# Four row groups of scores side by side, and a rotation of four bank pairs, in a causal attention on one core

### What does this kernel compute?

```python
# x: (4, 512, 128), f32; 16 heads of 8
x = x + layernorm(attn(layernorm(x)))        # the first attention, causal: the change acts here
x = x + layernorm(six_local_layers(layernorm(x)))   # local attention and FFN, six layers

def attn(x):
    ...                                      # q, k, v: projections, rotary, gelu; (4, 16, 512, 8) each
    scores = jnp.einsum('bhqd,bhkd->bhqk', q, k) * scale
    scores = jnp.where(causal[None, None], -jnp.inf, scores)
    attn = jax.nn.softmax(scores, axis=-1)
    out = jnp.einsum('bhqk,bhkd->bhqd', attn, v)
    return out.transpose(0, 2, 1, 3).reshape(b, s, E) @ wo + bo
```

### What was edited?

The two rounds now take opposite pairs of row groups in the same step (`max_step`, `exp_step`), both with the same number of columns, and the second round's matmuls are issued between the first round's score matmuls and its mask matmuls. The ring grows from three pairs of banks to four. The banks that held the mixing and the turns are now slots of this ring: one ("turn") at the end of a group for the turned maxima and the mixed heads, one ("out") after step 4 for the turned output. The four mixing steps of a group stand together at its end, with the turn of the maxima after the first of them.

```diff
-A_GROUPS, A_STEPS, A_ROW = 4, 8, 9
+A_GROUPS, A_STEPS, A_ROW, OUT_AFTER = 4, 8, 9, 4
...
-        ps_r = [ctx.enter_context(nc.psum_tensor(f"ps_r{i}", [P, 512], F32)) for i in range(2)]
+        ps_rr = ctx.enter_context(nc.psum_tensor("ps_r", [P, 2, 512], F32))
+        ps_r = [ps_rr[:, 0, :], ps_rr[:, 1, :]]
...
-        a_ring = [ps_s[:, :, :], ps_z[:, 0:2, :], ps_z[:, 2:4, :]]
+        a_ring = [ps_s[:, :, :], ps_rr[:, :, :], ps_z[:, 0:2, :], ps_z[:, 2:4, :]]
...
-        for i in range(GROUPS + 1):
-            order = [("max", i, 0)] + [step for n in range(1, A_STEPS) for step in (("max", i, n), ("exp", i - 1, n - 1))] + [("exp", i - 1, A_STEPS - 1)]
-            a_plan += [step for step in order if 0 <= step[1] < GROUPS]
+        for i in range(GROUPS + 2):
+            order = [step for n in range(A_STEPS) for step in (("max", i, n), ("exp", i - 1, n), ("out", i - 2, n))]
+            a_plan += [step for step in order if 0 <= step[1] < GROUPS and (step[0] != "out" or step[2] == OUT_AFTER)]
+            a_plan += [("turn", i, 0)] if i <= GROUPS else []
 
         def ring(kind, group, n):
 
             at = a_plan.index((kind, group, n))
             return a_ring[at % len(a_ring)], a_plan[at - len(a_ring)] if at >= len(a_ring) else None
+
+        def max_step(n):
+
+            return TT - 1 - n // 2, n % 2
+
+        def exp_step(n):
+
+            return n // 2, 1 - n % 2
...
-            for i in range(GROUPS + 2):
+            for i in range(1, GROUPS + 1):
                 for n in range(A_STEPS):
-                    if n == 1 and i >= 2:
-                        act.wait_ge(a_oturned.sem, a_oturned.done(i - 3))
-                        act.wait_ge(a_mixed.sem, a_mixed.done(i - 2, TT - 1))
-                        nc.scalar.activation(a_o_feat[:, :], ps_r[0][:, :], ACT.Copy).then_inc(a_ocopied.sem, 1)
-                    if 1 <= i <= GROUPS:
-                        kt, pair = n // 2, n % 2
-                        slot, _ = ring("exp", i - 1, n)
-                        act.wait_ge(a_mixed.sem, a_mixed.done(i - 2, kt))
-                        act.wait_ge(a_lowered.sem, a_lowered.done(i - 1, n))
-                        nc.scalar.activation(a_pt[kt][:, 2 * pair:2 * pair + 2, :], slot[:, :, 0:SEQ - P * kt], ACT.Exp,
-                                             scale=float(A_HD ** -0.5)).then_inc(a_exp.sem, 1)
+                    kt, pair = exp_step(n)
+                    slot, _ = ring("exp", i - 1, n)
+                    act.wait_ge(a_mixed.sem, a_mixed.done(i - 2, kt))
+                    act.wait_ge(a_lowered.sem, a_lowered.done(i - 1, n))
+                    nc.scalar.activation(a_pt[kt][:, 2 * pair:2 * pair + 2, :], slot[:, :, 0:SEQ - P * kt], ACT.Exp,
+                                         scale=float(A_HD ** -0.5)).then_inc(a_exp.sem, 1)
+                slot, _ = ring("turn", i, 0)
+                act.wait_ge(a_oturned.sem, a_oturned.done(i - 2))
+                act.wait_ge(a_mixed.sem, a_mixed.done(i - 1, TT - 1))
+                nc.scalar.activation(a_o_feat[:, :], slot[:, 1, :], ACT.Copy).then_inc(a_ocopied.sem, 1)
...
-                    if n == 5 and i >= 2:
+                    if n == OUT_AFTER + 1 and i >= 2:
                         normalise(i - 2)
...
             def wait_slot(before):
-                if before is not None and before[0] == "max":
-                    pe.wait_ge(a_max.sem, a_max.done(before[1], before[2]))
-                elif before is not None:
-                    pe.wait_ge(a_exp.sem, a_exp.done(before[1], before[2]))
+                if before is None:
+                    return
+                kind, group, n = before
+                if kind == "max":
+                    pe.wait_ge(a_max.sem, a_max.done(group, n))
+                elif kind == "exp":
+                    pe.wait_ge(a_exp.sem, a_exp.done(group, n))
+                elif kind == "out":
+                    pe.wait_ge(a_onorm.sem, a_onorm.done(group))
+                else:
+                    pe.wait_ge(a_aug.sem, a_aug.done(min(group, GROUPS - 1)))
+                    pe.wait_ge(a_ocopied.sem, a_ocopied.done(group - 1))
 
             def score_for_max(group, n):
-                b, g, qt, pair = group // A_GROUPS, group % A_GROUPS, n // 2, n % 2
+                b, g = group // A_GROUPS, group % A_GROUPS
+                qt, pair = max_step(n)
                 slot, before = ring("max", group, n)
                 pe.wait_ge(ones_in.sem, 64)
                 pe.wait_ge(a_moved[b % 2].sem, a_moved[b % 2].done(b // 2, 16 * 2 * A_HEADS - 1))
@@ -852,12 +872,17 @@
                     rows = slice(WIN * (2 * pair + e), WIN * (2 * pair + e + 1))
                     nc.tensor.matmul(slot[:, e, 0:P * (qt + 1)], a_qpad[rows, 4 * (b % 2) + g, P * qt:P * (qt + 1)], a_kpad[rows, 4 * (b % 2) + g, 0:P * (qt + 1)],
                                      start=True, stop=False, skip_group_check=True)
+
+            def cut_later_keys(group, n):
+                qt, pair = max_step(n)
+                slot, _ = ring("max", group, n)
                 for e in range(2):
                     ins = nc.tensor.matmul(slot[:, e, P * qt:P * (qt + 1)], ident_bf[:, :], causal_bf[:, :], start=False, stop=True, skip_group_check=True)
                 ins.then_inc(a_scored.sem, 1)
...
             def mix_heads(group, kt):
                 b, g = group // A_GROUPS, group % A_GROUPS
-                if kt == 0:
-                    pe.wait_ge(a_ocopied.sem, a_ocopied.done(group - 1))
+                slot, before = ring("turn", group + 1, 0)
+                wait_slot(before)
                 pe.wait_ge(a_kept.sem, a_kept.done(group, 2 * kt + 1))
                 for j in range(4):
                     col = A_ROW * (4 * j + g)
-                    ins = nc.tensor.matmul(ps_r[0][WIN * j:WIN * (j + 1), P * kt:SEQ], a_vrow[:, b, kt, col:col + WIN], a_pt[kt][:, j, :],
+                    ins = nc.tensor.matmul(slot[WIN * j:WIN * (j + 1), 1, P * kt:SEQ], a_vrow[:, b, kt, col:col + WIN], a_pt[kt][:, j, :],
                                            start=(kt == 0), stop=(kt == TT - 1), skip_group_check=True)
                 ins.then_inc(a_mixed.sem, 1)
 
             def turn_max(group):
-                pe.wait_ge(a_onorm.sem, a_onorm.done(group - 2))
+                slot, before = ring("turn", group, 0)
+                wait_slot(before)
                 pe.wait_ge(a_max.sem, a_max.done(group, A_STEPS - 1))
                 for t in range(TT):
-                    ins = nc.tensor.transpose(ps_r[1][:, P * t:P * (t + 1)], a_nmax[:, t, :], ident[:, :])
+                    ins = nc.tensor.transpose(slot[:, 0, P * t:P * (t + 1)], a_nmax[:, t, :], ident[:, :])
                 ins.then_inc(a_mturned.sem, 1)
 
             def turn_out(group):
-                pe.wait_ge(a_aug.sem, a_aug.done(min(group + 1, GROUPS - 1)))
-                pe.wait_ge(a_onorm.sem, a_onorm.done(group - 1))
+                slot, before = ring("out", group, OUT_AFTER)
+                wait_slot(before)
                 pe.wait_ge(a_ocopied.sem, a_ocopied.done(group))
                 for t in range(TT):
-                    ins = nc.tensor.transpose(ps_r[1][:, P * t:P * (t + 1)], a_o_feat[:, P * t:P * (t + 1)], ident[:, :])
+                    ins = nc.tensor.transpose(slot[:, 0, P * t:P * (t + 1)], a_o_feat[:, P * t:P * (t + 1)], ident[:, :])
                 ins.then_inc(a_oturned.sem, 1)
 
             for i in range(GROUPS + 2):
                 for n in range(A_STEPS):
                     if i < GROUPS:
                         score_for_max(i, n)
-                    if n and 1 <= i <= GROUPS:
-                        score_for_exp(i - 1, n - 1)
-                    if n == 2 and i >= 2:
-                        mix_heads(i - 2, TT - 1)
-                    if n == 4 and i >= 2:
+                    if 1 <= i <= GROUPS:
+                        score_for_exp(i - 1, n)
+                    if i < GROUPS:
+                        cut_later_keys(i, n)
+                    if n == OUT_AFTER and i >= 2:
                         turn_out(i - 2)
-                    if n in (4, 6) and 1 <= i <= GROUPS:
-                        mix_heads(i - 1, n // 2 - 2)
                 if 1 <= i <= GROUPS:
-                    score_for_exp(i - 1, A_STEPS - 1)
-                    mix_heads(i - 1, 2)
+                    mix_heads(i - 1, 0)
                 if i < GROUPS:
                     turn_max(i)
+                if 1 <= i <= GROUPS:
+                    for kt in range(1, TT):
+                        mix_heads(i - 1, kt)
```

More of the change, by code:

```diff
@@ L632, in normalise @@
                 b, g = group // A_GROUPS, group % A_GROUPS
-                o = ps_r[1][:, :].rearrange("p (t j n) -> p t j n", t=TT, j=4)
+                slot, _ = ring("out", group, OUT_AFTER)
+                o = slot[:, 0, :].rearrange("p (t j n) -> p t j n", t=TT, j=4)
                 dve.wait_ge(a_oturned.sem, a_oturned.done(group))
@@ L642, in _ @@
                     if i < GROUPS:
```

(10 more changed lines are left out.)

### Where does the old version spend its time?

How to read it: one execution, slowest core, us unless ns; L and a number is a source line. 1 busy time by engine, 2 the same in 40 slices (tenths; PEclk the granted TensorE clock), 3 DMA queues, 4 the chain that set the end, 5 groups by cost and what they waited for, 6 DMA issues and landing times.

```text
span 2375.5 us, 48249 instructions
## 1 busy us (share of the span) xinstructions
PE 2139.2 (90%) x20232; PEld 944.7 (40%) x20232; DVE 1621.5 (68%) x2739; ACT 908.6 (38%) x1388; POOL 922.6 (39%) x726
## 2 busy tenths in 40 slices
PE   5999995799998999989999999999999998999985
PEld 2334442344433443434434443444344434443432
DVE  5224444577778777787677767787777778777763
ACT  2123332234335433444344344434354335433530
POOL 2011112354345444543354345444443444444530
PEclk9559997689999999999999899999999999999987
DMA  2200000221232222322222223113221232222200
GB/s 54 69 0 10 10 1 1 71 68 42 54 107 58 68 49 70 92 58 58 71 72 60 57 64 93 48 45 94 72 77 39 57 107 53 51 51 72 57 17 18
DMA packets 104046, 131.55 MB, mean 55 GB/s; under 512 B 28530, under 2 KB 48144, under 8 KB 103824
## 3 DMA queue, kind: packets, MB, share of 16 engines
q1 hardware_dynamic: 103828, 128.46, 21.4%
HBM read 24.54 MB, written 1.05 MB: 11 GB/s over the span
## 4 chain that ended last, share of the span: by engine, by line
PE 53%; DVE 23%; POOL 9%; SPq 4%; ACT 4%; DMA 3%; issue 3%; DVEq 0%; POOLq 0%; ACTq 0%
PE ps_z L1039 10%; PE ps_r L957 8%; DVE t L713 4%; SPq L417 4%; PE ps_z L990 4%; PE ps_z L965 4%; POOL prob L490 3%; POOL prob L486 3%; DMA t<-t 3%; PE ps_z L853 3%; PE ps_z L866 3%; PE ps_s L1015 3%; DVE prob L741 2%; PE ps_z L1032 2%; DVE sinv L745 2%
## 5 line engine op out<-in xcount | busy, mean ns | idle before, releaser
L713 DVE TENSOR_TENSOR t<-ps_r,rot 128x1024 f32<-128x1024 f32 x384 | 461.4, 1211 | 211.9 <-PE ps_r L957 158.1
L957 PE MATMUL ps_r<-xs,w_qk_sb 128*128 128x512 f32 x768 | 429.9, 643 | 97.8 <-ACT sq L543 97.7
L543 ACT ACTIVATE sq<-ps_r 128x512 f32<-128x512 f32 x384 | 229.1, 596 | 500.8 <-DVE t L713 497.9
L480 POOL TENSOR_TENSOR q_hat<-t 128x512 f32<-128x512 f32 x192 | 243.7, 1270 | 323.9 <-DMA t<-t 323.9
L1039 PE MATMUL ps_z<-z,vo 128*128 128x512 f32 x768 | 350.0, 599 | 2.2 <-ACT z L565 2.2
L480 POOL TENSOR_TENSOR k_hat<-t 128x512 f32<-128x512 f32 x192 | 244.1, 1276 | 259.3 <-DMA t<-t 258.9
L486 POOL TENSOR_TENSOR prob<-prob,rnorm 128x1024 f32<-128x1024 f32 x96 | 182.7, 1904 | 357.1 <-DVE prob L741 357.1
L565 ACT ACTIVATE z<-ps_z 128x512 f32<-128x512 f32 x384 | 213.4, 601 | 200.5 <-PE ps_z L1032 199.5
L957 PEld LDWEIGHTS ps_r<-xs,w_qk_sb 128*128 128x128 f32 x768 | 122.5, 192 | 318.4 <-ACT sq L543 219.2
L1015 PEld LDWEIGHTS ps_s<-k_hat,q_hat 64*32 64x32 f32 x12288 | 193.3, 112 | 87.2 <-issue 87.2
L1015 PE MATMUL ps_s<-k_hat,q_hat 64*32 64x64 f32 x12288 | 225.8, 226 | 0.0
(11 more groups left out here) (149 smaller groups left out, 2595.3 us busy)
## 6 DMA issues: line engine op xcount, KB each, us to landing
t<-t SPq DMA_DIRECT2D x1536, 64.0 KB, 2.0
rot<-in_dram SPq DMA_DIRECT2D x12, 512.0 KB, 4.9
w_qk_sb<-in_dram SPq DMA_DIRECT2D x24, 256.0 KB, 3.0
w_vt_sb<-in_dram SPq DMA_DIRECT2D x6, 512.0 KB, 4.2
w_o_sb<-in_dram SPq DMA_DIRECT2D x6, 512.0 KB, 5.4
z<-q_hat SPq DMA_DIRECT2D x128, 16.0 KB
w_sb<-in_dram SPq DMA_DIRECT2D x6, 341.0 KB
x_tok<-in_dram SPq DMA_DIRECT2D x4, 256.0 KB, 3.4
```

The source lines that it names most:

```text
L480: nc.gpsimd.tensor_tensor(dst, t12[:, slot, 0, :], t2[:, slot, :], ALU.add).then_inc(added.sem, 1)
L543: nc.scalar.activation(sq[:, n % SQ_SLOTS, :], ps_r[n % 2][:, :], ACT.Square).then_inc(squared.sem, 1)
L713: nc.vector.tensor_tensor(t12[:, slot, :, :], ps_r[n % 2][:, :].unsqueeze(1).to_broadcast([P, 2, SEQ]), rot[:, n // PAIRS, :, :], ALU.mult ...
L957: nc.tensor.matmul(ps_r[n % 2][:, :], w_qk_sb[:, n, :], xs[:, seq, WIN:WIN + SEQ], start=True, stop=True).then_inc(projected.sem, 1)
```

### What were the times without the change?

| What | Value |
| --- | --- |
| median of 3 runs | 2381.06 us (2369.56 to 2383.13) |
| profiled execution, its own time | 2377.22 us |
| profiled execution, span | 2375.5 us |
| TensorE busy, matmul (PE) | 2139.2 us, 90% |
| VectorE busy (DVE) | 1621.5 us, 68% |
| ScalarE busy (ACT) | 908.6 us, 38% |
| GpSimd busy (POOL) | 922.6 us, 39% |

### Did it help?

Change in run time: -3.4%.

| | before | after |
| --- | --- | --- |
| median of 4 runs | 2377.42 us | 2297.91 us |
| lowest and highest | 2369.56 to 2383.13 us | 2290.80 to 2313.61 us |
| profiled execution, span | 2375.5 us | 2311.9 us |

The ratio is 0.9661, 95% interval 0.9608 to 0.9714: 79.5 us less. Ratios compare fast runs alone, so one slow run of the kernel before, 2432.30 us beside the last experiment, is not in them. The predicted 2324 us was 26 us too high and its range, from 2302, missed the time by 4 us.

A forecast was written before the change was run, and what follows sets the result against it. TensorE was taken to set the pace, busy 16.73 of 17.14 us a group. Minus 44 us at full clock and minus 16 at half clock, less a few for the stage's ends, gave 2324 us, range 2302 to 2350.

The forecast's parts named there:

- if that stretch stays about 106 us long: Half-clock stretch at the stage's start: groups take some 22 us, not 29.8; 1.2 more groups fit, minus 16 us.
- 60 us for the whole: Whole stage: minus 44 us from full-clock periods and minus 16 us from the half-clock stretch.
- 12.5: Number of group periods run at full clock, each going from 17.1 to 13.6 us: minus 44 us.
- 13.6 us predicted: One group's period at full clock: 17.1 - 5.9 + 2.4 = 13.6 us.
- minus 5.9 us: Each group: issuing the second score round beside the first hides one round of 2 x 2.95 us.
- a step that runs partly alone: Step 6 of the second round, held up by the "out" slot's normalisation, gives back 0.4 us a group.
- The new waits: Each group: 0.9 us of ring waits, about 1.1 us until the "out" slot is normalised for second-round step 6.
- The strongest way to the other side: Rounds' matmuls don't overlap across different sources; only new waits stay, 1.5 us in 16 groups: 2405 us; slower by over 1%: 0.03.

The follow-up runs named there:

- the last experiment: Kernel before with only the four mixing steps of a group put together at its end; 2344.38 us, ratio 0.9800.

### Why was the prediction too high?

**The main cause of the gain was named rightly.** The prediction said that issuing the second round of scores beside the first, on the other two row groups, hides one round. With everything changed except that overlap, the kernel ran at 0.9958 of the kernel before; with the overlap at 0.9661. So 3.0 of the 3.4 percent hang on it (intervals 0.9915 to 1.0000 and 0.9608 to 0.9714). Part of that is the period of a group at full clock, 13.26 us with the overlap and, by an estimate, 16.7 without it (a group took 18.06 us there, of which a mixing step and a turn at half clock are 1.3 us too many); the rest is time at a lower clock, of which the kernel without the overlap has more. In the trace of the changed kernel both rounds' 512-column pairs together take 1.05 us, one pair alone took 1.06. The Trainium skill, "TensorEngine Tiling (Array Packing)", section Key Properties, says that different tiles can load weights and multiply in parallel; these rows agree.

**The step that failed: "if that stretch stays about 106 us long".** The prediction took it, without a reason, that a new order of the same matmuls leaves the stretch at a granted clock of 0.50 (1.2 of 2.4 GHz) as long as it was. It had lasted from about 58 to 174 us; in the changed kernel it ended at 76. Of the 87.7 us that the stage lost from its first to its last augmented queries, 15 periods of 3.88 us less are 58 us, and the remaining 30 us are the clock: before, 300.8 - 15 x 17.14 = 43.7 us lay above the full-clock periods, now 213.1 - 15 x 13.26 = 14.2 us, nearly all of it later falls of the clock. The prediction had 60 us for the whole. By its own figures (106 us hold 3.6 groups of 29.8 us, or 4.8 of 22) what lies above the full-clock periods would have gone from 45 to 40 us: 5 us where the traces show 30. That is the miss. A smaller slip goes the other way: 15 periods less the 3.5 at half clock leave 11.5 at full clock, not 12.5, about 3.5 us.

**What brought the clock back.** In the half-clock stretch of the kernel before, TensorE was busy 113.68 of 115.00 us, so it was not idleness that held the clock low; some 88 us of it are pairs on two row groups. With the overlap from the first group on, the clock rose at about 76 us, within the first overlapped steps. With the overlap held back to group 4 it rose at about 94 us, as the first group was mixed, before any overlap. With only the mixing put in one go in the kernel before, no overlap at all, it rose at about 96.5 us, and the kernel ran at 0.9800 (0.9736 to 0.9864). Each kernel was traced once, but two more that mixed in one go, with little or no overlap in their first group, rose at about 94.5 and 96.5 us too. In each of these the rise came in or right behind a stretch in which four groups of the array, of rows or of columns, worked side by side. In the kernel before the clock rose at about 173.8 us, right behind a turn and a mixing step (1.11 and 1.94 us) too, but the same two steps stood at 141.01 us with no rise; why the later and not the earlier, no run here shows. So the change of order brought the rise forward, by the run with the mixing alone, but what exactly decides it stays open. The Trainium skill, "TensorE: Matmul & The Clock Gate", section What's actually happening, says that the throttled state is the default and activity releases it. These rows don't bear that out for activity of every kind: the clock came back behind stretches on four groups, and not in the 115 us of mostly pairs in which TensorE was busy for 113.68.

**What the clock gave back.** The new order also brought pauses of TensorE, and the clock fell again in places. In the kernel without the overlap, the wait for the normalisation (0.69 + 0.17 + 0.30 us a group) was followed by some microseconds at half clock in every group: mean granted clock 0.86 from 98 to 360 us. In the changed kernel it was 0.92 from 78 to 282 us. With the mixing in one go alone TensorE never paused from 97 to 300 us, and the clock was 1.00 throughout. But the pauses alone don't decide. With the overlap in the first four groups only, these ran at 1.00 from 76 to 134 us, with TensorE idle for 4.2 of 58 us, and at 0.87 behind that, idle for 11 of 206. With three bank pairs it was idle for only 9.5 of 275 us, and the clock was 0.65. So the length of the pauses doesn't order these kernels by their clock, and what in the steps around a pause decides, no run separates. The mean of the changed kernel's last 14 periods is therefore 14.26 and not 13.26 us, 14 us in all.

**The period: 13.6 us predicted, 13.26 measured, by terms that partly cancel.**

- "minus 5.9 us" for the hidden round, with 0.4 us back for a step that runs partly alone, was too much. In the chains of one group the pairs of both rounds took 11.05 us before and take about 6.5 us now: 4.5 us less and not 5.5. One reason is that a pair costs less behind a pair than behind a mask or a mixing step, and a round that follows the other has the lower price: with the overlap alone undone, the second round's pairs cost 0.86 us for 512 columns, 0.65 for 384, 0.43 for 256, not 1.06, 0.84 and 0.63. The other is that the second round's last two steps already stood side by side in the kernel before, 0.42 us for both and not 0.84 (start us, us, what):

```profile
299.28 0.38 PE L866 MATMUL ps_z<-xc,z 32*128 32x128 f32 x2
299.29 0.38 PE L866 MATMUL ps_s<-xc,z 32*128 32x128 f32 x2
```

- The new waits, 0.9 us for the ring and 1.1 us for the turned output's slot, were too much as well. In the 13.26 us period TensorE stands still for 13.26 - 12.04 = 1.22 us, and in the 17.14 us period it had stood still for 0.41: 0.8 us more.
- Left out was the mixing in one go, which alone took 17.14 to 15.78 us. In the changed kernel its own steps take 2.42 us, 1.43 of them the last three together, where scattered they took about 2.7.

Together these make 4.5 + 0.3 - 0.8 = 4.0 us less, and 3.88 were measured.

The 0.2 us difference between a pair behind a pair and a pair behind a mask bears on a line of the Trainium skill, "TensorEngine Tiling (Array Packing)", section Key Properties: changing the tiling mode drains TensorE. The measured 1.06 and 0.86 us agree, though the mask is also bf16 where the pairs are f32, and no run separates the two.

**The strongest way to the other side** was that the rounds would not overlap and the new waits would give 2405 us. They did overlap. But with the fourth bank pair taken away, and the mixing and the turns in two banks of their own again, they mostly no longer did: in six of eight steps the second round started later than the first, most clearly where it waited for the previous reduction (1.24 us), the granted clock fell to a mean of 0.65, and the kernel ran at 1.0163 (1.0096 to 1.0231). So in this order of steps the rotation of four pairs is needed for the gain, and it isn't its source.

### What carries over to other kernels?

Where matmuls use only part of the array's rows, look for independent work on the other rows and issue it right beside them, and count the bank pairs that both streams need before their consumers are done; one pair too few turned this gain into a loss. Treat the granted clock as part of the change: here a new order of the same matmuls ended a stretch at 0.50 some 98 us earlier, though TensorE had been busy in it all along, and brought shorter falls later on. When pricing a matmul, take the row whose neighbours match the new order, since the same pair cost 1.06 us behind a mask and 0.86 us behind a pair.

### What did the runs show of the hardware?

- TensorE was busy 113.68 of 115.00 us at a granted clock of 0.50 and didn't come out of it until 174 us; with the four mixing steps together it came out at about 96.5 us.
- Pauses of about a microsecond in each group went with a mean granted clock of 0.86 (overlap undone) and 0.65 (three bank pairs), while the same scores without a pause ran at 1.00; but overlapped groups with such pauses ran at 1.00 too, from 76 to 134 us in the kernel with overlap in its first four groups.
- Taken alone, mixing in one go brought the ratio to 0.9800; within the full change but without the overlap, the ratio was 0.9958. The parts don't add, and no run here separates the wait for the shared slot from the clock that falls behind it.
